# Moving the first level of the final eight-row sum from VectorE to GpSimd

### What is the reference?

```python
y = jnp.einsum('ecf,efd->ecd', h, w_down).reshape(E * C, d)
y_tok = y[loc] * flat_w[:, None]
out = jnp.zeros((T, d), dtype=x.dtype).at[tok].add(y_tok)      # K = 8 rows per token
...
x = x + jnp.tanh(g_ffn[1]) * _L1_ffn_ref(_layernorm(x, axis=-1), ...)
```

### What does the change do?

For tiles 0 to 6 GpSimd waits for the tile's load and does the first addition, and counts `acc_done`; VectorE waits for that count and does the other levels. Tile 7 stays with VectorE altogether.

```diff
@@ gpsimd, after the scatters
             run_steps(pool, NE, 8, [(0, scatter)])
+
+
+            for t in range(NT - 1):
+                y = yall[:, t]
+                pool.wait_ge(yk_ld[(t + 1) // 2], 16)
+                pool.tensor_tensor(y[:, 0:4 * DM], y[:, 0:4 * DM], y[:, 4 * DM:8 * DM], ALU.add).then_inc(acc_done, 1)
@@ vector, after the experts
             for t in range(NT):
                 y = yall[:, t]
-                dve.wait_ge(yk_ld[(t + 1) // 2], 16)
-                link(dve.tensor_tensor(y[:, 0:4 * DM], y[:, 0:4 * DM], y[:, 4 * DM:8 * DM], ALU.add))
+                if t < NT - 1:
+                    dve.wait_ge(acc_done, (NST - 1) * (NB - PAIRED // NST) + t + 1)
+                else:
+                    dve.wait_ge(yk_ld[(t + 1) // 2], 16)
+                    link(dve.tensor_tensor(y[:, 0:4 * DM], y[:, 0:4 * DM], y[:, 4 * DM:8 * DM], ALU.add))
                 link(dve.tensor_tensor(y[:, 0:2 * DM], y[:, 0:2 * DM], y[:, 2 * DM:4 * DM], ALU.add))
                 link(dve.tensor_tensor(y[:, 0:DM], y[:, 0:DM], y[:, DM:2 * DM], ALU.add))
                 dve.scalar_tensor_tensor(out=xres[:, t, :], in0=y[:, 0:DM], scalar=tg[:, 3:4], in1=xres[:, t, :],
```

### Where does the old version spend its time?

One profiled execution on the slowest core, in us unless ns is written; L12 is line 12 of the kernel. 1 busy time (PEld: TensorE's weight loads), 2 busy tenths in 40 slices (PEclk: granted clock), 3 DMA queues, 4 the chain that ended last, 5 costly groups with the idle time before them and its releaser, 6 DMA issues. The chain is left out here.

```text
span 636.4 us, 10808 instructions
## 1 busy us (share of the span) xinstructions
PE 524.8 (82%) x2660; PEld 402.1 (63%) x2660; DVE 449.8 (71%) x1390; ACT 364.0 (57%) x991; POOL 284.6 (45%) x289
## 2 busy tenths in 40 slices
PE   6965788778899999999989999998821999999600
PEld 4521354445678887778878789987611888888400
DVE  4838987776969789787676585575540688888658
ACT  3969775644879778695656856654410445455200
POOL 1514644435675456664047137017424355655500
PEclk9976598988899999999999999998965999999955
DMA  7313666654532023300982039202195358987395
GB/s 252 92 53 74 196 186 197 172 169 169 171 100 100 19 83 100 99 2 17 308 234 81 2 91 363 86 18 100 70 277 187 95 163 266 289 284 219 107 382 212
DMA packets 88602, 96.74 MB, mean 152 GB/s; under 512 B 7234, under 2 KB 80602, under 8 KB 87530
## 3 DMA queue, kind: packets, MB, share of 16 engines
q1 hardware_dynamic: 77498, 75.66, 39.3%
q0 software_dynamic: 6144, 17.34, 7.4%
q10 hardware_dynamic: 4912, 3.17, 1.8%
HBM read 60.20 MB, written 35.78 MB: 151 GB/s over the span
## 5 line engine op out<-in xcount | busy, mean ns | idle before, releaser
L955 PE MATMUL ps<-big 128*128 128x256 f32 (+6 forms) x1864 | 435.5, 374 | 35.6 <-DVE ps L1453 13.3
L955 PEld LDWEIGHTS ps<-big 128*128 128x128 f32 (+2 forms) x1864 | 301.0, 183 | 124.6 <-DVE ps L1453 30.8
L595 POOL TENSOR_TENSOR big<-big 128x512 f32<-128x512 f32 x64 | 87.1, 1362 | 126.8 <-DVE big L1462 101.9
L630 POOL DMA_INDIRECT dispatched<-big x64 | 62.5, 976 | 82.7 <-DVE big L1658 48.5
L659 POOL DMA_INDIRECT expert_out<-big x64 | 61.4, 959 | 55.7 <-issue 42.4
L845 ACT ACTIVATE big<-big 128x256 f32<-128x256 f32 x128 | 57.9, 502 | 43.9 <-DVE big L1581 43.5
L1570 DVE CUSTOM_DVE_ANT_0 big<-ps,big 128x256 f32<-128x256 f32 x128 | 48.9, 418 | 36.0 <-PE ps L955 33.2
L834 ACT ACTIVATE big<-big 128x256 f32<-128x256 f32 x128 | 63.4, 499 | 2.6 <-DVE big L1570 2.0
L752 ACT ACTIVATE big<-big 128x255 f32<-128x255 f32 x128 | 56.9, 498 | 2.0 <-issue 1.0
L935 ACT ACTIVATE big<-ps 128x256 f32<-128x256 f32 x64 | 24.5, 383 | 40.8 <-PE ps L1315 40.6
L955 PE MATMUL ps<-big,ident 128*128 128x512 f32 x68 | 47.0, 781 | 0.4
(11 more groups left out here) (198 smaller groups left out, 645.0 us busy)
## 6 DMA issues: line engine op xcount, KB each, us to landing
dispatched<-initrec SPq DMA_DIRECT2D x8, 1092.0 KB, 9.0
big<-dispatched SPq DMA_DIRECT2D x32, 273.0 KB
big<-state_rows SPq DMA_DIRECT2D x16, 512.0 KB, 5.4
expert_out<-zeros SPq DMA_DIRECT2D x8, 1024.0 KB, 7.5
big<-in_L_ffn_w_gate SPq DMA_DIRECT2D x32, 256.0 KB, 5.3
big<-in_L_ffn_w_up SPq DMA_DIRECT2D x32, 256.0 KB, 5.6
big<-in_L_ffn_w_down SPq DMA_DIRECT2D x32, 256.0 KB, 5.4
big<-expert_out SPq DMA_DIRECT2D x3, 2048.0 KB, 13.8
```

The source lines that it names most:

```text
L595: pool.tensor_tensor(place, hst[s % 2], c_row(s), ALU.mult).then_inc(prod_done, 1)
L630: pool.indirect_dma_start(xg_dram, bass.IndirectOffsetOnAxis(loc[:, (2 * b + h) % 4, i:i + 1], 0), rec[:, (2 * b + h) % 4, :], None).then_ ...
L955: mm = lambda o, a, b, s, e, **k: pe.matmul(o, a, b, start=s, stop=e, **k)
```

### How long did it take before?

| | |
|---|---|
| median of 3 runs | 639.83 us (636.65 to 640.09) |
| the profiled execution's own time | 638.09 us |
| its span | 636.4 us |
| busy over the span | TensorE 82%, VectorE 71%, ScalarE 57%, GpSimd 45% |
| VectorE, 128x1024 add, 8 times | 9.8 us busy, 1220 ns each |
| idle before those adds, for their loads | 11.1 us, the longest 9.1 us |
| last GpSimd instruction | starts at 602.05 us |
| loads of the final sum issued | from 604.52 us |
| last VectorE instruction | starts at 633.75 us |

### What was predicted before the run?

VectorE was taken to bound the last 32 us; serial work with GpSimd ends at 641.1 against 634.2 us, less hidden start-up +6.3 us, with slightly incomplete exclusion +5.7 us: 645.5 us, range 640.5 to 648.5.

### What happened to the run time?

New time over old: 1.009, so slower.

The kernel with the change took 645.38 us in the median of 9 runs (642.29 to 647.64), against 640.09 us (636.65 to 642.13) for 9 runs of the kernel before beside it: a ratio of 1.009, 95% interval 1.0069 to 1.0111. It is 5.3 us slower.

What follows compares the result with a forecast made beforehand.

Steps and rivals of the forecast that it cites:

- What bounds the stage: Last 32 us: VectorE is the limit once loads are in, six tiles back to back from 614.27 us, 2.84 us each.
- the engines take turns: Final sum: VectorE operations reading two SBUF operands stand still during GpSimd's adds, so six tiles take 2.4 + 1.6 = 4.0 us each.
- The length of GpSimd's add: First level on GpSimd: 1024 columns should cost about 2.4 us, from 1.26 us for 512; lower bound 1.89 us.
- How much hides: Final sum: about 0.1 us of start-up hides in each of some six blocked operations, which leaves +6.3 us.
- a little less than full exclusion: Final sum: engines not wholly serial, which lowers the predicted loss from +6.3 us to +5.7 us.
- Tile 0: Start of the final sum: tile 0's extra 1.2 us falls into the 2.03 us idle before tile 1.
- The way out that was named: Final sum: no exclusion, GpSimd paces it, end at 633.1 us, 638.7 us measured; no chance of its own given.

### Why was the prediction right?

The change moved the first level of a final sum, seven adds of 128x1024, from VectorE to GpSimd. The prediction was 645.5 us (640.5 to 648.5) from 639.83 us before; measured were 645.38 us against 640.09 us.

**What bounds the stage.** The prediction read that VectorE, not the loads, sets the end once tile 1 has landed, with a tile every 2.84 us. That held: in the kernel before, VectorE works from 614.27 to 634.23 us without waiting for a load.

**The main cause: the engines take turns.** The prediction took from one scan stretched from 1.19 to 1.93 us, under a GpSimd add in an earlier stage, that VectorE stands still while GpSimd adds, if both read two operands from SBUF. The runs show that this is what costs the time. In the changed kernel VectorE's adds of 0.69 and 0.42 us took 2.8 and 2.4 us under GpSimd's adds. With VectorE's second operand taken from PSUM in the lower levels and the final update (which leaves most of the sum out), and GpSimd's adds and all waits as in the changed kernel, they took 0.69 and 0.42 us again and the kernel 639.67 us. With fills of the same length on GpSimd instead of the adds (the first level left out), and VectorE reading both operands from SBUF, it took 639.37 us. The kernel before took 639.23 us beside these runs. And with seven adds on GpSimd that nobody waits for, put beside the unchanged VectorE work, it took 651.54 us. So the move replaces 1.22 us of VectorE's time by up to 2.33 us of standstill. This agrees with the Trainium skill, SBUF — State Buffer, section "Who interferes with whom": a VectorE instruction with two SBUF inputs contends with a GpSimd instruction that reads SBUF, not with one that only writes it.

**The length of GpSimd's add.** The prediction had an estimate of 2.4 us for 1024 columns, from 1.26 us for 512 columns; the add took 2.33 us when nothing held it up. Over six adds the estimate is 0.4 us too much. The Trainium skill, GPSIMD Engine Reference, section "3.1 Elementwise — side-by-side cycle accounting", has 4497 ns for 2048 columns, which as an estimate is half of it, 2.25 us, for 1024. The measured 2.33 us lies 0.08 us above that.

**How much hides: the term that was mis-sized.** Take the stretch from the first work on tile 1 to the end of the last VectorE instruction: 19.96 us before. The prediction's sum, wholly serial, was 6 x 4.0 + 2.84 = 26.8 us, with 2.4 us of GpSimd and 1.6 us of VectorE for each of six tiles and 2.84 us for tile 7; in the changed kernel it was 25.04 us. Beside the 0.4 us of the shorter add, and 0.1 us from VectorE's 1.58 us per tile instead of 1.6, that is about 1.3 us hidden. The prediction had 0.1 us for each of six blocked operations, 0.6 us, and a further 0.6 us for "a little less than full exclusion" that it had no row for. In fact five VectorE operations ran beside GpSimd's six adds, 2.70 us of work (0.69 + 0.42 + 0.48 + 0.69 + 0.42). The adds alone are 6 x 2.32 = 13.92 us, so one after the other all this is 16.62 us. From the start of the first add (616.45 us) to the end of the fifth operation (631.81 us) it took 15.36 us: 1.26 us hidden, 0.25 us for each operation. Part of it is the 0.33 us in which GpSimd waited for tile 3. The sum that durations carried, +6.3 us, was 1.2 us too high against the stretch's +5.08 us; the further 0.6 us, a guess, brought it near. So the mechanism was right, but that 645.5 us came within 0.2 us of the measured time is in part luck.

**Tile 0.** Its longer way was to fall into the idle time before tile 1. It did: VectorE finished tile 0 at 615.53 us, and tile 1's add began at 616.45 us.

**The way out that was named.** Without the exclusion the prediction put the end 1.1 us earlier, at 638.7 us. The two kernels with the conflict taken out (a second operand from PSUM; fills instead of adds) bear this out: stretches of 19.09 and 19.11 us against 19.96 us, 0.9 us shorter, and times of 639.67 and 639.37 us that can't be told from the kernel before (639.23 us). So the idea had next to nothing to gain even on engines that run side by side: GpSimd would have paced the stage with 2.33 us per tile, and VectorE has tile 6's lower levels and all of tile 7, 1.6 + 2.9 us, after it.

### What carries over to other kernels?

Before work goes from VectorE to an idle GpSimd, look at what VectorE does meanwhile: if its operations read two SBUF operands and GpSimd's read SBUF too, the move adds GpSimd's duration to the path (2.33 us here) and takes VectorE's off (1.22 us), so it loses, for three tiles of eight (642.99 us against 639.23 us) as for seven (645.38 us against 640.09 us). These GpSimd adds all read two operands; one that reads a single operand was not run. The adds cost nothing beside VectorE operations whose second operand was in PSUM, and fills on GpSimd cost nothing beside operations with two SBUF operands. Such a conflict isn't in the waits of a profile: with the adds that nobody waits for, VectorE's 512-column adds rose from 692 to 1449 ns on average with no wait for GpSimd. It is found by comparing the mean duration of one and the same operation in two stretches or two kernels. The kernel before held such a pair already, two groups of scans of one shape in the state scan:

```profile
L1462 DVE TENSOR_TENSOR_SCAN big<-big 128x512 f32<-128x512 f32 x32 | 44.5, 1392 | 0.0
L1462 DVE TENSOR_TENSOR_SCAN big<-big,ps 128x512 f32<-128x512 f32 x32 | 38.9, 1215 | 3.6 <-ACT big L752 2.9
```

With an operand in PSUM all 32 took 1187 to 1221 ns, although for 15 of them a two-operand GpSimd instruction ran beside them for 0.2 us or more. With both operands in SBUF 13 were stretched, up to 1948 ns, each of them with a GpSimd instruction beside it; the other 19 took 1.19 to 1.22 us.

### What did the runs show that was not expected?

- GpSimd's adds lose little. In the run with seven adds that nobody needs, six took 17.11 us (2.85 us each instead of 2.33) while VectorE finished six operations, most of which waited for one add each. In these rows the engines take about one instruction each in turn, so the engine with the longer instructions gets most of the time.
- GpSimd's writes beside two-operand reads of VectorE cost nothing: GpSimd filled 7 x 2700 columns in 16.3 us, and VectorE's 512-column adds were at 693 ns, against 692 ns before.
- On GpSimd a 1024-column multiply of a tile by itself takes 1.89 us, an add of two different ranges 2.33 us. Which of the two differences, the operation or the operands, makes the 0.44 us was not separated.
